# Last unit's second norm, quantisation, FFN and closing sums split into its two batches, on ScalarE and VectorE, each half stored by itself

## The edit

Unit 15's work behind its second statistics gets stages of its own, for each of its two batches (`j` is 0 or 1, 256 of the 512 columns). Of the norm ScalarE does the two tiles of batch 0 and VectorE those of batch 1. TensorE transposes each half into its own PSUM bank, ScalarE quantises each half in its own instruction, and TensorE multiplies each half into `p_num` rather than `p_y`, one bank for each half. VectorE evicts half 0, ScalarE half 1. The bias and the final sum, which GpSimd did for the whole unit, are done on VectorE half by half, and the sync engine stores each half when its sum is done. Units 0 to 14 are as before. Fourteen semaphores are added.

```diff
+LAST = U - 1
...
+        p_end_h2T = [p_h2T[:, 0:S], bank[0][:, 0:S // 2].bitcast(BF16)]
...
-                if not live(u):
+                if not 0 <= u < LAST:
...
-            for n in range(2):
-                sp.wait_ge(ob_free[n], 16 + 16 * (U // 2))
+            for j in range(BPU):
+                sp.wait_ge(end_ob_done[j], 1)
+                half = slice(TPB * j, TPB * (j + 1))
+                sp.dma_start(out_v[LAST][:, half], ob[:, LAST % 2, half]).then_inc(ob_free[LAST % 2], 16)
+            sp.wait_ge(ob_free[0], 16 + 16 * (U // 2))
+            sp.wait_ge(ob_free[LAST % 2], 16 + 16 * (U // 2) + 16)
@@ -313,6 +327,29 @@
+            def end_norm2():
+                s = LAST % 2
+                act.wait_ge(nmr2_done, count(LAST))
+                act.wait_ge(h2T_filled, count(LAST, 2))
+                for t in range(TPB):
+                    last = nc.scalar.activation(h2[:, s, t], x2[:, LAST % 3, t], ACT.Identity,
+                                                scale=rs2[:, s, t:t + 1], bias=nmr2[:, s, t:t + 1])
+                last.then_inc(end_h2_done[0], 1)
+
+            def end_quantise(j, is_small):
+                with act.If(is_small == 1):
+                    act.wait_ge(end_h2T_filled[j], 1)
+                    act.nop(nofuse=True)
+                    nc.scalar.activation(q8[:, LAST % 2, j * S:(j + 1) * S], p_end_h2T[j], ACT.Copy,
+                                         scale=rsc[:, 0:1], saturate=False).then_inc(end_q8_done[j], 1)
+
+            def end_move_y():
+                half = slice(TPB, TPU)
+                act.wait_ge(end_y_filled[1], 1)
+                act.wait_ge(yc_done, count(LAST, 2))
+                nc.scalar.activation(yb[:, LAST % 2, half], p_num[:, half, 0:D], ACT.Copy,
+                                     scale=ysc[:, 0:1]).then_inc(end_yb_done[1], 1)
...
             var_eps2(15)
             quantise_if_small(14, is_small)
             move_y(14)
-            norm2(15)
-            quantise_if_small(15, is_small)
-            move_y(15)
+            end_norm2()
+            end_quantise(0, is_small)
+            end_quantise(1, is_small)
+            end_move_y()
...
             pow2(15)
             add_bias(14)
             final_sum(14)
-            add_bias(15)
-            final_sum(15)
...
+            def end_norm2():
+                s = LAST % 2
+                dve.wait_ge(nmr2_done, count(LAST))
+                dve.wait_ge(h2T_filled, count(LAST, 2))
+                for t in range(TPB, TPU):
+                    last = nc.vector.tensor_scalar(h2[:, s, t], x2[:, LAST % 3, t], rs2[:, s, t:t + 1],
+                                                   nmr2[:, s, t:t + 1], ALU.mult, ALU.add)
+                last.then_inc(end_h2_done[1], 1)
+
 
+            def end_quantise_if_wide(is_small):
...
+                with dve.If(is_small == 0):
+                    dve.wait_ge(end_h2T_filled[0], 1)
+                    dve.wait_ge(end_h2T_filled[1], 1)
+                    dve.nop(nofuse=True)
+                    nc.vector.tensor_scalar(qv[:, 0:S], p_end_h2T[0], rsc[:, 0:1], None, ALU.mult)
+                    link_nth(8, nc.vector.tensor_scalar(qv[:, S:W], p_end_h2T[1], rsc[:, 0:1], None, ALU.mult))
+                    round_e4m3fn(q16[:], W, link_nth)
+                    for j in range(BPU):
+                        nc.vector.tensor_copy(qe[:, j:j + 1], rsc[:, 0:1]).then_inc(end_q8_done[j], 1)
+
+            def end_half(j):
+                s, half = LAST % 2, slice(TPB * j, TPB * (j + 1))
+                if j == 0:
+                    dve.wait_ge(end_y_filled[j], 1)
+                    dve.wait_ge(yc_done, count(LAST, 2))
+                    nc.vector.tensor_scalar(yb[:, s, half], p_num[:, half, 0:D], ysc[:, 0:1], None,
+                                            ALU.mult).then_inc(end_yb_done[j], 1)
+                dve.wait_ge(end_yb_done[j], 1)
+                dve.wait_ge(ob_done, count(LAST, 2))
+                nc.vector.tensor_tensor(yc[:, s, half], yb[:, s, half], fb[:].unsqueeze(1).to_broadcast([P, TPB, D]),
+                                        ALU.add).then_inc(end_yc_done[j], 1)
+                dve.wait_ge(end_yc_done[j], 1)
+                dve.wait_ge(ob_free[s], 16 * (LAST // 2) + 16)
+                nc.vector.tensor_tensor(ob[:, s, half], x2[:, LAST % 3, half], yc[:, s, half],
+                                        ALU.add).then_inc(end_ob_done[j], 1)
...
             quantise_if_wide(14, is_small)
             residual(15)
             stats2(15)
-            quantise_if_wide(15, is_small)
+            end_norm2()
+            end_quantise_if_wide(is_small)
+            end_half(0)
+            end_half(1)
...
+            def end_transpose_h2(j, *freed):
+                pe.wait_ge(end_h2_done[j], 1)
+                wait_freed(freed)
+                for t in range(TPB * j, TPB * (j + 1)):
+                    a = t % TPB
+                    last = nc.tensor.transpose(p_end_h2T[j][:, a * P:(a + 1) * P], h2[:, LAST % 2, t], identb[:])
+                last.then_inc(end_h2T_filled[j], 1)
+
+            def end_ffn(j, is_small):
+                pe.wait_ge(end_q8_done[j], 1)
+                pe.wait_ge(t1_done, count(LAST))
+                pe.nop(nofuse=True)
+
+                def products(q):
+                    for t in range(TPB * j, TPB * (j + 1)):
+                        last = nc.tensor.matmul(p_num[:, t, 0:D], q[:, t * P:(t + 1) * P], fwq[:],
+                                                start=True, stop=True)
+                    last.then_inc(end_y_filled[j], 1)
+
+                with pe.If(is_small == 1):
+                    products(q8[:, LAST % 2])
+                with pe.If(is_small == 0):
+                    products(q16)
...
             project_o(15, (oT_done, 15))
             transpose_h2(14, (yb_done, 13))
             ffn(14, is_small, (q8_done, 14))
-            transpose_h2(15, (yb_done, 14))
-            ffn(15, is_small, (q8_done, 15))
+            end_transpose_h2(0, (yb_done, 14))
+            end_transpose_h2(1, (rope_done[1], LAST))
+            end_ffn(0, is_small)
+            end_ffn(1, is_small)
```

More of the change, by code:

```diff
@@ L186, in build @@
         ob_done = sem("ob_done")
+        end_h2_done = [sem(f"end_h2_done{j}") for j in range(BPU)]
+        end_h2T_filled = [sem(f"end_h2T_filled{j}") for j in range(BPU)]
+        end_q8_done = [sem(f"end_q8_done{j}") for j in range(BPU)]
+        end_y_filled = [sem(f"end_y_filled{j}") for j in range(BPU)]
+        end_yb_done = [sem(f"end_yb_done{j}") for j in range(BPU)]
+        end_yc_done = [sem(f"end_yc_done{j}") for j in range(BPU)]
+        end_ob_done = [sem(f"end_ob_done{j}") for j in range(BPU)]
         x_v = x.rearrange("(u j) (a p) d -> u p (j a) d", j=BPU, p=P)
@@ new lines, in end_quantise_if_wide, with link_nth @@
+            def end_quantise_if_wide(is_small):
+                def link_nth(n, ins):
+                    ins.then_inc(rounding[n], 1)
+                    dve.wait_ge(rounding[n], count(LAST))
+                    dve.nop(nofuse=True)
+                with dve.If(is_small == 0):
+                    dve.wait_ge(end_h2T_filled[0], 1)
+                    dve.wait_ge(end_h2T_filled[1], 1)
+                    dve.nop(nofuse=True)
+                    nc.vector.tensor_scalar(qv[:, 0:S], p_end_h2T[0], rsc[:, 0:1], None, ALU.mult)
[3 more added lines that the diff above has]
+                        nc.vector.tensor_copy(qe[:, j:j + 1], rsc[:, 0:1]).then_inc(end_q8_done[j], 1)
```

## What the kernel has to compute

```python
x = x + attn(layernorm(x), Wq, Wk, Wv, Wg, Wo, lepe_w, lepe_b)   # 8 heads of 16, rotary q and k
x = x + ffn(layernorm(x), kernel, input_scale, kernel_scale, bias)

# attn, for each batch and head
num = einsum('bshd,bhde->bshe', q, kv) * scale + vsum
den = einsum('bshd,bhd->bsh', q, ksum) * scale + seq_len
out = ((num / den + depthwise_conv5(v)) * (h @ Wg.T)) @ Wo.T

# ffn
x_q = (x.astype(bf16).astype(f32) / s_in).astype(float8_e4m3fn)
k_q = (kernel.astype(f32) / s_k).astype(float8_e4m3fn)
y = (dot(x_q, k_q) * (s_in * s_k)).astype(bf16) + bias
```

## Where the time went without the edit

| | |
|---|---|
| time, median of 3 runs | 184.47 us (184.2 to 184.47) |
| profiled execution, its own time | 184.33 us |
| its span | 182.5 us |
| PE, PEld busy | 159.8 us (88%), 138.3 us (76%) |
| DVE, ACT, POOL busy | 151.3 us (83%), 132.5 us (73%), 135.2 us (74%) |

### One profiled run, no edit

How to read it: one execution, slowest core, us unless ns; L and a number is a source line. 1 busy time by engine, 2 the same in 40 slices (tenths; PEclk the granted TensorE clock), 3 DMA queues, 4 the chain that set the end, 5 groups by cost and what they waited for, 6 DMA issues and landing times.

```text
span 182.5 us, 3845 instructions
## 1 busy us (share of the span) xinstructions
PE 159.8 (88%) x1125; PEld 138.3 (76%) x1125; DVE 151.3 (83%) x308; ACT 132.5 (73%) x354; POOL 135.2 (74%) x154
## 2 busy tenths in 40 slices
PE   0479979999999999999999999999999999996120
PEld 0358959887988989898989898989898998973010
DVE  0148999999999999999999999999999999995300
ACT  3453854878888979797979797988885886656540
POOL 1227065697989898989798988888889679479553
PEclk9999999999999999999999999999999999999955
DMA  4830000103030212112030303030303002002122
GB/s 134 226 102 0 0 0 7 57 0 115 4 98 19 74 46 66 54 46 74 20 95 5 110 7 115 4 115 0 115 7 115 2 4 57 2 4 57 57 57 57
DMA packets 19078, 9.71 MB, mean 53 GB/s; under 512 B 1520, under 2 KB 18800, under 8 KB 19056
## 3 DMA queue, kind: packets, MB, share of 16 engines
q1 hardware_dynamic: 18480, 9.19, 17.4%
q10 hardware_dynamic: 576, 0.26, 0.6%
HBM read 5.25 MB, written 4.19 MB: 52 GB/s over the span
## 4 chain that ended last, share of the span: by engine, by line
PE 78%; DVE 7%; issue 4%; DMA 3%; POOL 3%; SPq 1%; POOLq 1%; ACT 1%; DVEq 0%; ACTq 0%
PE bank L831 15%; PE bank L910 8%; PE p_num L895 8%; PE bank L876 8%; PE p_num L887 8%; PE bank L842 7%; PE bank L850 7%; PE bank L865 4%; PE bank L903 4%; PE bank L857 3%; PE bank L821 3%; DMA xs<-_attn_hidden_states_dram 3%; PE bank L929 2%; PE bank L919 2%; POOL yc L472 1%
## 5 line engine op out<-in xcount | busy, mean ns | idle before, releaser
L456 POOL TENSOR_TENSOR qk<-rc,rs 128x512 f32<-128x512 f32 x32 | 40.3, 1275 | 10.4 <-DVE rs L611 10.4
L831 PE MATMUL bank<-w_qk,hT 128*128 128x256 f32 x128 | 34.4, 396 | 1.0 <-DVE w_o L556 1.0
L625 DVE SCALAR_TENSOR_TENSOR acc<-bank,conv_w,acc 128x510 f32<-128x510 f32 (+1 forms) x48 | 34.6, 720 | 0.1
L313 ACT ACTIVATE h<-x,nmr,rs 128x128 bf16<-128x128 f32 x64 | 26.3, 482 | 7.4 <-POOL nmr L449 7.4
L250 ACT ACTIVATE h<-xs,nmr,rs 128x128 f32<-128x128 f32 x64 | 26.2, 486 | 3.9 <-POOL nmr L440 3.9
L831 PEld LDWEIGHTS bank<-w_qk,hT 128*128 128x128 f32 x128 | 24.0, 199 | 4.9 <-ACT hT L261 1.4
L438 POOL TENSOR_TENSOR rs<-ve,minus_half 128x4 f32<-128x4 f32 x16 | 16.3, 1018 | 12.5 <-ACT ve L241 12.4
L447 POOL TENSOR_TENSOR rs<-ve,minus_half 128x4 f32<-128x4 f32 x16 | 16.3, 1017 | 11.0 <-ACT ve L304 11.0
L609 DVE TENSOR_TENSOR rc<-bank,cos_t 128x512 f32<-128x512 f32 x32 | 21.8, 682 | 2.6 <-PE bank L831 2.6
L467 POOL TENSOR_TENSOR acc<-acc,outer 128x508 f32<-128x508 f32 x16 | 20.3, 1272 | 2.3 <-DVE acc L625 2.3
L842 PEld LDWEIGHTS bank<-w_v,hT 128*128 128x128 f32 x128 | 17.6, 200 | 5.7 <-issue 5.3
(11 more groups left out here) (72 smaller groups left out, 331.1 us busy)
## 6 DMA issues: line engine op xcount, KB each, us to landing
xs<-_attn_hidden_states_dram SPq DMA_DIRECT2D x16, 256.0 KB, 2.8
out_dram<-ob SPq DMA_DIRECT2D x16, 256.0 KB, 2.6
cos_t<-in_cos_dram SPq DMA_DIRECT2D x1, 256.0 KB, 4.6
sin_t<-in_sin_dram SPq DMA_DIRECT2D x1, 256.0 KB, 5.3
mask<-in_mask_dram SPq DMA_DIRECT2D x1, 68.0 KB, 3.9
w_raw<-in_L_attn_Wq_dram ACTq DMA_DIRECT2D x1, 64.0 KB, 2.6
w_raw<-in_L_attn_Wk_dram ACTq DMA_DIRECT2D x1, 64.0 KB, 3.0
ident<-in_ident_dram SPq DMA_DIRECT2D x1, 64.0 KB, 3.2
```

Of the source, the lines that this page charges most:

```text
L313: last = nc.scalar.activation(h2[:, s, t], x2[:, u % 3, t], ACT.Identity, scale=rs2[:, s, t:t + 1], bias=nmr2[:, s, t:t + 1])
L456: nc.gpsimd.tensor_tensor(qk[:, u % 2, j].rearrange("p q t d -> p t q d"), rc[:, j].rearrange("p a h (q d) -> p (a h) q d", q=2), rs[:, j] ...
L625: nc.vector.scalar_tensor_tensor(out=part, in0=p_vT[:, :, lo + off:hi + off], scalar=conv_w[:, k:k + 1], in1=part, op0=ALU.mult, op1=ALU.a ...
L831: last = nc.tensor.matmul(p_qk[j][:, a].rearrange("p h d -> p (h d)"), hT[:, u % 3, t * P:(t + 1) * P], w_qk[:].rearrange("p a q d -> p (a ...
```

## A guess before measuring

The prediction took unit 15's unhidden chain in the last 10 us to set the end. The last sum 2.2 us earlier and the store perhaps 0.4 us sooner summed to about 2.6 us, giving 181.9 us, between 181.1 and 182.8.

## On the chip

Faster: a run takes 1.6% less time than it did.

The kernel takes 181.36 us (181.11 to 181.48) where it took 184.33 in the same session, a ratio of 0.9838 with a 95% interval of 0.9825 to 0.9852: 2.97 us less. The profiled execution took 181.48 us with a span of 179.7; before it was 184.33 and 182.5.

What follows compares the result with a forecast made beforehand.

Steps and rivals of the forecast that it cites:

- ScalarE's two norm tiles: Start of unit 15's end chain: two norm tiles instead of four take about 0.85 of the 1.63 us, ending at 173.5.
- half 0's products: TensorE's products for unit 15's first half: ready near 175.2 us, after quantisation at 174.5; half 1's near 175.6.
- VectorE's queue: After half 0's products, VectorE is the bottleneck; its last sum ends near 177.6 us, 2.2 us earlier than 179.78.
- the start of the norm: Unit 15's norm on ScalarE: start stays at 172.65 us, since ScalarE still evicts unit 14 first.
- five passes: VectorE's evict, bias, sum, then bias, sum, 256 columns each: about 0.43 us apiece, 2.4 us with semaphores.
- A dependent pass: Between dependent VectorE passes at unit 15's end: some 0.07 us of semaphore.
- VectorE's passes: Unit 15's closing bias and sums: about 0.43 us per 256-column pass, against 1.15 us per pass on GpSimd before.
- The last store: At the kernel's end: carries 128 KB instead of 256, landing perhaps 0.4 us sooner than the 2.6 us.
- The shared norm: Unit 15's norm: ScalarE does two tiles in about 0.85 of 1.63 us while VectorE's two run beside them.
- The prediction's rival: Outside unit 15's chain: added semaphores, branches and shifted code cost more than the 2.6 us gained; slower given 0.02.

## Looking back

### Why the prediction was right

It forecast 181.9 us in a range of 181.1 to 182.8, and 181.36 was measured; it forecast a gain of 2.6 us, and 2.97 came (ratio 0.9838, interval 0.9825 to 0.9852).

**Main cause.** Behind unit 15's second statistics almost no other work is left, so what shortens its chain shortens the kernel. The chain from the norm's start to the end of the last sum fell from 7.13 to 4.51 us, for two reasons that were shown apart: the closing sums moved from GpSimd to VectorE's shorter passes, and the unit was split so that its halves overlap on several engines. With only the two closing sums moved to VectorE, the unit whole, the chain took 5.86 us and the kernel 183.22: 1.10 less than before. With the unit split and everything but the sums as in the change, the chain took 5.92 us and the kernel 182.76: 1.56 less, of which the halved last store, behind the chain, is about 0.4. Both together give 2.97. The 0.3 us over the sum of the two times is no more than the uncertainty of these runs.

The four traces say where each reason acts. The split takes 1.6 us from the stretch between the norm's start and the first bias (4.75 and 4.71 us whole, 3.14 and 3.11 split). It makes the sums longer, because two passes over half the columns cost more than one over all: 2.38 us becomes 2.78 on GpSimd, and 1.15 becomes 1.40 on VectorE. VectorE therefore saves 1.23 us on a whole unit and 1.38 on a split one, which is why the two reasons together give a little more than the sum of each alone. Within the split, the separate PSUM banks and VectorE's eviction of half 0 were not undone by themselves.

**Half 0 through the stages.** The prediction walked half 0 through the stages. It put ScalarE's two norm tiles at 0.85 us (0.86 measured) and half 0's products at 2.55 us behind the norm's start (2.56: 172.88 to 175.44). From there it expected VectorE's queue to set the end, and it did: half 1 was evicted at 176.45 us, and its bias started at 176.66, behind half 0's sum. It put the start of the norm at 172.65 us; in the profiled execution it was 172.88, because TensorE's clock fell earlier in this execution (see the last section).

**The sums on VectorE.** This is the term that was mis-sized: five passes (evict, bias and sum of half 0, bias and sum of half 1) were put at 2.4 us and took 1.92 (175.47 to 177.39). Each was priced like a 272-column f32 product, 0.433 us. The eviction with 0.48 and the f32 sums with 0.42 fit that, but the two bias additions have bf16 on all sides and took 0.29 and 0.28. A dependent pass started 0.03 to 0.04 us behind the one before, not 0.07. In the profiled execution the norm's later start, 0.23 us, hid half of this error, and the spans differ by 2.80 us where 2.6 was forecast.

The Trainium skill bears on both prices, in "VectorE: DVE Perf Modes": the section on the TRN2 errata gives (N+151)/0.96 ns for an f32 `tensor_tensor` add of N columns, and the perf-mode tier table gives `tensor_tensor` twice the rate for bf16 in SBUF. Worked out from these with N halved for bf16, an estimate, 256 columns take 424 ns in f32 and 291 in bf16. The trace agrees with 424 and 288 ns.

**GpSimd against VectorE.** The prediction expected VectorE's passes to replace slower ones, and they did: on 512 columns the bf16 bias takes 1.15 us on GpSimd and 0.42 on VectorE, the f32 sum 1.16 and 0.69. With GpSimd doing the sums by halves, a pass of 256 columns took 0.67 us. At 512 columns GpSimd's pass is 1.7 times as long in f32 and 2.7 times in bf16. The Trainium skill's "GPSIMD Engine Reference", in the section on elementwise cycle accounting, has a factor of 1.96 for an f32 `tensor_tensor` add of 2048 columns. The trace's 1.7 in f32 is somewhat below that.

**The store.** The last store was to save 0.4 us by carrying 128 KB instead of 256, out of a median of 2.6. The last whole store took 2.3 us from issue to landing, and the halved one 1.8. From the last sum to the span's end it is 2.30 to 2.35 us in three kernels with a half store, 2.72 to 2.86 in three with a whole one. With the whole store put back alone, the kernel took 181.69 us, 0.33 more, with intervals that overlap; the stretches carry this reading.

**What the sum hid.** The shared norm counted for 0.8 us in the prediction's sum, and the stretch from the norm's start to the transposes did fall from 1.69 to 0.92 us, by 0.77. But with all four tiles back on ScalarE, each pair still releasing its own half, the chain is only 0.10 us longer (181.56 us, a difference from 181.36 that the intervals do not resolve). The 0.77 us come from releasing half 0 after two tiles. VectorE's help with the other two adds almost nothing, since they hide behind half 0's transposes. Whether sharing the norm would pay with the unit whole was not tried.

**The other side.** The prediction's rival, that added semaphores and shifted code cost more at the launch's ends than the chain gives, was not seen: unit 15's residual starts at 168.90 us against 168.88, and the launch is 1.78 us longer than its span against 1.83.

### What to carry to other kernels

At the end of a pipelined kernel, where the last unit's chain runs alone, an engine that suits the steady state need not be the right one: move the closing passes to the engine with the shortest single pass, if it is idle there, and split the unit so that the next stage starts on its first half. A split makes the passes themselves cost more in sum, so it pays where stages on several engines follow each other. Price each pass by its own operand types, not by the nearest column count. A stage's difference between two traces is not the worth of the part that was changed in it: undo that part alone before it is credited.

### What the runs showed of the hardware

TensorE's granted clock falls from 2.4 to 1.2 GHz at the end of each of the six profiled executions, but not at the same place. The windows of the kernel before and then of the kernel after (the window and its length in us; busy us of PE, PEld, DVE, ACT and POOL; granted clock as a share of 2.4 GHz; DMA share; GB/s), each with the line of unit 14's four products:

```profile
168.00:169.50 1.50, 1.24 (x12) 0.87 (x10) 0.62 (x1) 1.01 (x3) 1.42 (x2) 1.00 0.00 0
169.50:171.00 1.50, 0.00 (x0) 0.00 (x0) 0.83 (x3) 0.60 (x3) 0.30 (x2) 1.00 0.25 73
171.00:172.50 1.50, 0.39 (x4) 0.23 (x4) 0.00 (x0) 0.80 (x2) 1.08 (x2) 1.00 0.36 102
...
171.63 0.39 PE L929 MATMUL bank<-fwq,q 128*128 128x128 bf16 x4 [2.17 <-ACT q L321]
```

```profile
168.00:169.50 1.50, 1.26 (x12) 0.90 (x11) 0.60 (x1) 1.03 (x3) 1.42 (x2) 1.00 0.00 0
169.50:171.00 1.50, 0.00 (x0) 0.00 (x0) 0.85 (x3) 0.58 (x3) 0.30 (x2) 0.66 0.23 67
171.00:172.50 1.50, 0.60 (x4) 0.35 (x4) 0.28 (x2) 0.59 (x2) 1.11 (x2) 0.50 0.37 108
...
171.66 0.60 PE L1034 MATMUL bank<-fwq,q 128*128 128x128 bf16 x4 [2.17 <-ACT q L358]
```

Up to 171 us TensorE's busy time is the same within 0.02 us in each window, and no work of the change has begun; yet the clock is down by then in one and up in the other. Unit 14's four products took 0.60 us instead of 0.39, and the norm started 0.23 us later. In the four kernels of the experiments, three of which have the split end, the same products took 0.39 us. So this is a difference between executions and not a price of the change; what picks the moment of the fall was not settled. An estimate from the mean clock of windows of 1 and 1.5 us puts the fall at 170.0 us in the kernel after, at 173.3 in the kernel before, and between 172.2 and 173.1 in the other four. In all six the transposes and products of unit 15's chain come later and run at 1.2 GHz, so the chains' lengths are compared at one clock.
